# Expert biases kept in PSUM, an earlier turn of the job plan, and other places for the last normalisations and scatters

## What was changed

The four sums of biases stay in PSUM and are added from there; the copies to `bias_all` are gone. Rows and biases of the first four pure tiles are added in one instruction each, ahead of the loop. The plan is turned ahead of the last two pure outputs, where it was ahead of the last one, and the first mixed tile is turned ahead of the last pure output. ScalarE keeps that tile between the first two weight fetches. From tile 11 on, `finish` stands in the step of the tile's `moments`, behind the step's second `add`. A table says which scatters follow which deviation. Four small steps of the pure plan move by one unit of the attention.

```diff
-        bias_banks = (ps_s[1], ps_m)
+        bias_banks = (ps_s[0], ps_s[1], ps_m, ps_s[0])
...
-            def scattered(k):
-
-                return 0 if k < 2 else k - 1 if k < 7 else min(k, TILES)
+            SCATTERED = (0, 0, 1, 1, 2, 3, 4, 6, 7, 8, 9, 10, 12, 13, 14, 15, 16)
...
-                for t in range(scattered(k), scattered(k + 1)):
+                for t in range(SCATTERED[k], SCATTERED[k + 1]):
                     scatter(t)
...
             fetch(PURE_JOBS, pair[0])
+            keep_turned(PURE)
             fetch(PURE_JOBS + 1, pair[1])
             keep_sum(PURE - 1)
-            keep_turned(PURE)
...
-                    if u == COUNT_UNIT + 2:
-                        for link in range(13, 17):
-                            plan_pure(link)
...
+                    if u == COUNT_UNIT + 3:
+                        for link in range(13, 17):
+                            plan_pure(link)
...
-            def keep_biases(a, bank, made):
-
-                dve.wait_ge(bias_made, made)
-                v.tensor_copy(bias_all[:, 4 * a:4 * a + 4, :].rearrange("p t d -> p (t d)"), bank[:, 0:512]).then_inc(bias_ready, 1)
+            def bias_of(t):
+                return bias_banks[t // 4][:, P * (t % 4):P * (t % 4) + P]
 
             def base(t):
 
                 dve.wait_ge(rows_in[t], 16)
-                dve.wait_ge(bias_ready, 2)
-                v.tensor_tensor(acc[:, t, :], rows_all[:, t, 0:D], bias_all[:, t, :], ALU.add).then_inc(based, 1)
-
-            def base_pure(t):
-
-                dve.wait_ge(kept, t + 1)
-                dve.wait_ge(rows_in[t], 16)
-                v.tensor_tensor(acc[:, t, :], acc[:, t, :], rows_all[:, t, 0:D], ALU.add).then_inc(rows_added, 1)
-
-            def bias_pure(t):
-
-                dve.wait_ge(bias_ready, 3 if t < 4 else 1)
-                dve.wait_ge(rows_added, t + 1)
-                v.tensor_tensor(acc[:, t, :], acc[:, t, :], bias_all[:, t, :], ALU.add).then_inc(bias_added, 1)
+                dve.wait_ge(bias_made, 2 if t // 4 == 2 else 4)
+                v.tensor_tensor(acc[:, t, :], rows_all[:, t, 0:D], bias_of(t), ALU.add).then_inc(based, 1)
+
+            def rows_pure(first, last):
+
+                dve.wait_ge(kept, last)
+                for t in range(first, last):
+                    dve.wait_ge(rows_in[t], 16)
+                v.tensor_tensor(acc[:, first:last, :], acc[:, first:last, :], rows_all[:, first:last, 0:D], ALU.add).then_inc(rows_added, 1)
+
+            def bias_pure(first, last):
+
+                dve.wait_ge(bias_made, 4 if first else 2)
+                dve.wait_ge(rows_added, 2 if first else 1)
+                into = acc[:, first:last, :].rearrange("p t d -> p (t d)")
+                v.tensor_tensor(into, into, bias_banks[first // 4][:, 0:P * (last - first)], ALU.add).then_inc(bias_added, 1)
...
-            keep_biases(1, ps_s[1], 1)
-            keep_biases(3, ps_m, 2)
+            PROMPT = 11
+
+            rows_pure(0, 4)
+            bias_pure(0, 4)
             for u in range(PURE, STEPS):
...
                 if u == PURE:
-                    keep_biases(0, ps_s[0], 3)
-                    base_pure(0)
+                    rows_pure(4, PURE)
                 if job_is(2 * u + 1):
                     hidden(2 * u + 1)
-                if u == PURE:
-                    bias_pure(0)
-                if 0 <= i - 1 < TILES:
+                if 0 < i <= PROMPT:
                     finish(i - 1)
                 if i < TILES:
                     moments(i)
-                if u == PURE + 1:
-                    keep_biases(2, ps_s[1], 4)
                 if u < TILES:
                     base(u)
-                if i + 1 < PURE:
-                    base_pure(i + 1)
-                    bias_pure(i + 1)
+                if u == PURE:
+                    bias_pure(4, PURE)
                 if first_add and job_is(2 * u - 1):
                     add(2 * u - 1, min(i + 1, MIXED), pair[1])
+                if PROMPT <= i < TILES:
+                    finish(i)
...
                 if j == PURE_JOBS - 1:
+                    turn_rows(PURE)
+                if j == PURE_JOBS - 2:
                     pe.wait_ge(weights_set, 1)
...
-            turn_rows(PURE)
             pe.wait_ge(b2_spread, 2)
             pe.wait_ge(weights_t_ready, 1)
-            pe.wait_ge(xt_all_ready, 3)
-            sum_biases(1, ps_s[1], 1)
-            sum_biases(3, ps_m, 2)
             pe.wait_ge(plan_ready, 1)
+            sum_biases(0)
+            sum_biases(2)
...
                 if u == PURE:
-                    sum_biases(0, ps_s[0], 3)
-                    pe.wait_ge(bias_ready, 1)
-                    sum_biases(2, ps_s[1], 4)
+                    pe.wait_ge(xt_all_ready, 3)
+                    pe.wait_ge(bias_added, 1)
+                    sum_biases(1)
+                    sum_biases(3)
```

More of the change, by code:

```diff
@@ L153, in build @@
         b2_by_tile = w_full[:, 0:4, :].rearrange("p a (b d) -> p (a b) d", d=D)
-        bias_all = w_full[:, 4:8, :].rearrange("p a (b d) -> p (a b) d", d=D)
         expert_weight = sb("expert_weight", [P, TILES, E])
@@ L293, in build @@
         hid_ready = [sem(f"hid_ready{i}") for i in range(2)]
-        b2_spread, weights_set, weights_turned, weights_t_ready, bias_made, bias_ready, based, rows_added, bias_added, added = (
+        b2_spread, weights_set, weights_turned, weights_t_ready, bias_made, based, rows_added, bias_added, added = (
             sem("b2_spread"), sem("weights_set"), sem("weights_turned"), sem("weights_t_ready"), sem("bias_made"),
-            sem("bias_ready"), sem("based"), sem("rows_added"), sem("bias_added"), sem("added"))
+            sem("based"), sem("rows_added"), sem("bias_added"), sem("added"))
         stats2_ready, mv2_ready, veps2_ready, rstd2_ready, y2_ready = (
@@ L1204, in moments @@
                 if t < PURE:
-                    dve.wait_ge(bias_added, t + 1)
+                    dve.wait_ge(bias_added, t // 4 + 1)
                 else:
@@ L1530, in turn_rows, with sum_biases @@
                 nc.tensor.transpose(ps_t[:, 0:P], rows_all[:, t, 0:D], ident[:]).then_inc(rows_turned, 1)
-            def sum_biases(a, bank, made):
+            def sum_biases(a):
                 part = HALVES[a // 2]
-                return nc.tensor.matmul(bank[:, 0:512], expert_weight_t[part, :],
+                nc.tensor.matmul(bias_banks[a][:, 0:512], expert_weight_t[part, :],
                                         b2_by_tile[part, 4 * a:4 * a + 4, :].rearrange("p t d -> p (t d)"),
```

## What the kernel has to compute

```python
# x: 2 x 1024 x 128, 16 heads of 64, 8 experts of 128 -> 512 -> 128
x = layernorm(x + attention(x, w_qkv, w_gate, w_out))       # causal linear attention, gated
h = mod(x_flat[:, :2].sum(axis=1).astype(int32), 8)
sel = stack([h, mod(h + 1, 8)], axis=1)                     # two neighbouring experts for each row
for e in range(8):
    w = any(sel == e, axis=1) / 2
    y = maximum(x_flat @ W1[e] + b1[e], 0) @ W2[e] + b2[e]
    acc += w[:, None] * y
x = layernorm(x + acc)
```

## The kernel as it stood

| | before |
|---|---|
| median of 3 runs | 330.11 us (329.92 to 330.69) |
| profiled execution, its own time | 331.11 us |
| span of its profile | 329.4 us |
| TensorE busy | 306.5 us, 93% |
| VectorE busy | 237.9 us, 72% |
| ScalarE busy | 198.2 us, 60% |
| GpSimd busy | 124.3 us, 38% |
| mean granted TensorE clock | 0.988 |

### Its profile

How to read it: one execution, slowest core, us unless ns; L and a number is a source line. 1 busy time by engine, 2 the same in 40 slices (tenths; PEclk the granted TensorE clock), 3 DMA queues, 4 the chain that set the end, 5 groups by cost and what they waited for, 6 DMA issues and landing times.

```text
span 329.4 us, 14541 instructions
## 1 busy us (share of the span) xinstructions
PE 306.5 (93%) x5853; PEld 286.0 (87%) x5853; DVE 237.9 (72%) x828; ACT 198.2 (60%) x459; POOL 124.3 (38%) x181
## 2 busy tenths in 40 slices
PE   3999999999999999999999999999999889999940
PEld 3789899989999999999999999988899579999940
DVE  3866568778777877878788787799767388777740
ACT  4856755665566565755666556664569766667510
POOL 2717121323223132331323313235554246745543
PEclk9999999999999999999999999999999999999995
DMA  6999500100010010001001000001101101100000
GB/s 205 313 314 375 216 13 4 34 3 20 5 34 20 2 38 2 20 18 20 21 2 36 18 5 21 2 18 29 26 27 26 27 8 35 41 28 16 28 18 16
DMA packets 11697, 17.32 MB, mean 53 GB/s; under 512 B 1488, under 2 KB 7792, under 8 KB 11120
## 3 DMA queue, kind: packets, MB, share of 16 engines
q1 hardware_dynamic: 10096, 13.22, 12.8%
q0 software_dynamic: 1536, 3.17, 3.2%
HBM read 10.05 MB, written 6.33 MB: 50 GB/s over the span
## 4 chain that ended last, share of the span: by engine, by line
PE 89%; issue 3%; DVE 2%; POOL 2%; ACT 2%; DMA 1%; POOLq 0%; ACTq 0%; SPq 0%; DVEq 0%
PE ps_p L1260 30%; PE ps_p L1492 10%; PE ps_m L1409 9%; PE ps_o L1512 9%; PE ps_o L1326 6%; PE ps_o L1339 5%; PE ps_s L1303 4%; PE ps_t L1403 4%; PE ps_t L1315 4%; PE ps_m L1355 2%; PE ps_t L1355 2%; POOL out_dram L552 1%; PE ps_s L1254 1%; DMA w_full<-in_L_attn_w_qkv_dram 1%; DVE expo L1190 1%
## 5 line engine op out<-in xcount | busy, mean ns | idle before, releaser
L451 POOL TENSOR_TENSOR og<-num,rden 128x512 f32<-128x512 f32 x32 | 33.6, 1049 | 126.7 <-DVE num L796 126.7
L582 ACT ACTIVATE expo<-ps_p 128x512 f32<-128x512 f32 x64 | 38.4, 600 | 51.4 <-PE ps_p L1260 51.4
L769 DVE SCALAR_TENSOR_TENSOR qk<-expo,relu 128x512 f32<-128x512 f32 x64 | 44.2, 708 | 15.0 <-ACT relu L583 14.8
L1260 PE MATMUL ps_p<-xt_hi,w_hi 128*128 128x256 f32 x128 | 40.4, 316 | 2.0 <-DVE w_lo L1033 2.0
L1492 PE MATMUL ps_p<-xt_all,w_now 128*128 (+1 forms) x312 | 41.4, 277 | 0.7 <-ACT xt_all L664 0.6
L1492 PEld LDWEIGHTS ps_p<-xt_all,w_now 128*128 128x128 f32 x312 | 37.8, 192 | 1.4 <-ACT w_now L657 0.8
L583 ACT ACTIVATE relu<-ps_p 128x512 f32<-128x512 f32 x64 | 38.6, 603 | 0.0
L1260 PE MATMUL ps_p<-xt_hi,w_lo 128*128 128x256 f32 x128 | 37.1, 290 | 0.0
L1260 PE MATMUL ps_p<-xt_lo,w_hi 128*128 128x256 f32 x128 | 37.0, 289 | 0.0
L588 ACT ACTIVATE v<-ps_p 128x512 f32<-128x512 f32 x32 | 19.2, 599 | 25.1 <-PE ps_p L1260 23.2
L1260 PE MATMUL ps_p<-w_hi,xt_hi 128*128 128x256 f32 (+1 forms) x96 | 33.5, 349 | 0.3 <-ACT relu L583 0.2
(11 more groups left out here) (211 smaller groups left out, 840.4 us busy)
## 6 DMA issues: line engine op xcount, KB each, us to landing
lots<-rows_all SPq DMA_DIRECT2D x4, 1032.0 KB, 10.4
w_tab<-in_L_ffn_W_dram SPq DMA_DIRECT2D x1, 2048.0 KB, 10.8
x_in<-in_L_attn_x_dram SPq DMA_DIRECT2D x8, 128.0 KB, 3.0
w_full<-in_L_attn_w_qkv_dram SPq DMA_DIRECT2D x8, 128.0 KB, 3.2
x_res<-in_L_attn_x_dram SPq DMA_DIRECT2D x16, 64.0 KB, 1.9
w_full<-in_L_attn_w_qkv_dram SPq DMA_DIRECT2D x2, 256.0 KB, 4.5
w_full<-in_L_attn_w_gate_dram SPq DMA_DIRECT2D x2, 256.0 KB, 4.8
wo<-in_L_attn_w_out_dram SPq DMA_DIRECT2D x1, 512.0 KB, 5.6
```

Source lines behind the costliest of these rows:

```text
L451: nc.gpsimd.tensor_tensor(og[:], num[:], rden[:].broadcast_to([P, 2 * LOT, HD]), ALU.mult).then_inc(og_ready, 1)
L582: nc.scalar.activation(expo[f % 2][:], ps_p[f % 2][:], ACT.Exp)
L769: nc.vector.scalar_tensor_tensor(qk[:, LOT * g + f, :, :, :].rearrange("p a b t -> p (a b t)"), expo[f % 2][:], 1.0, relu[f % 2][:], ALU.m ...
L1260: last = nc.tensor.matmul(dst, lhs, rhs, start=(i == 0), stop=(i == 2))
```

## Expected

TensorE was taken to bound the mixed jobs, with GpSimd's chain of deviation, finish and scatter setting the end. Gains of 1.0, 1.8 and 1.8 us sum to 4.6 us, so 325.5 us, between 324.0 and 327.4 us.

## Measured

The edit saved 1.4% of the run time.

The new kernel takes 325.99 us (median of 6 runs, 325.66 to 326.74) beside 330.51 us for the kernel before (6 runs, 329.92 to 331.64). The ratio is 0.9857 with a 95% interval of [0.9837, 0.9878]: faster by 4.5 us. The forecast was 325.5 us. The profiled execution took 326.48 us and its span is 324.5 us.

What follows compares the result with a forecast made beforehand.

Steps and rivals of the forecast that it cites:

- The entry: TensorE's 0.96 us idle before the first mixed tile: turning the plan one output earlier and keeping the tile sooner gains 1.0 us.
- The stall: First mixed jobs: without four copies and per-tile adds on VectorE, TensorE's 1.22 us stall and 0.6 us of gaps go: 1.8 us.
- The tail: Tiles 12 to 15: finishing tile 12 in its own step starts GpSimd's chain 1.8 us earlier, period 3.19 us kept: 1.8 us.
- The way it could have ended slower: Early finishes hold VectorE for GpSimd and delay TensorE's adds: five steps cost 5.5 us, giving 331.0 us; chance of slower 0.04.

## Looking back

### Why the prediction was right, and where its terms were off

The kernel got faster by 4.5 us (330.51 to 325.99 us; the forecast was 325.5 us) for the reason forecast: TensorE bounds the mixed jobs, and two waits ahead of its unbroken stretch and part of the chain behind it were taken away. The part ahead of the mixed jobs varies by 2.1 us between executions, so the traces are compared from the first output matmuls of a pure job on. Counted so, the new kernel's last scatter stands 4.65 us earlier, and that is 1.18 us at the entry to the mixed jobs, 2.47 us around the stall that followed, the main cause, and 1.00 us in the tail. The forecast was 1.0, 1.8 and 1.8 us, 4.6 us in all. Two terms were too small and one too large, and their errors cancelled: that the sum comes so close is luck.

**The entry.** The forecast was that VectorE's plan is ready early, that the turn can move by one output and about 0.9 us, and that TensorE's wait of 0.96 us goes. That held. VectorE took up the plan 0.88 us earlier. With the early plan alone on the kernel before, the first mixed input matmuls came 1.19 us earlier, and the time fell by 1.25 us, with a ratio of 0.9962 [0.9948, 0.9976]. The stall behind the entry stayed at 1.21 us there, so the two are separate causes.

**The stall: the largest part.** The forecast was that the relu of job 11 stands behind a copy of biases and a row add, and that this delay runs on into TensorE's stall of 1.22 us ahead of job 13's output; the four copies and the per-tile adds gone, VectorE would be ahead, and the stall and about 0.6 us of small gaps would go. That held: up to job 13's output 1.85 us came back, 1.39 us at the stall itself and 0.46 us in small gaps ahead of it, against 1.8 us. What was not in the sum is the restart. From job 13's output to the third group of eight matmuls behind it, TensorE took 3.32 us after the stall (271.22 to 274.54 us) and 2.79 us in the new kernel (267.96 to 270.75 us). These 0.53 us are most of the 0.62 us that came back between job 13's output and the input matmuls of the last job.

Order was a smaller part of the cause: with the relu moved to the front and all copies and adds kept, the stall fell from 1.22 to 0.83 us and the trace gained 0.75 us. The amount of work is another: with two copies and five adds put back on the new kernel's VectorE behind the relu, add 11 came 0.71 us later, TensorE was held 0.06 us and lost 0.44 us with the restart. What lies between these two is not separated; the waits between dependent adds, gone from the new kernel, are an estimated 0.6 us of it, and no run tried them alone. Add 11 started 10.83 us behind the first mixed inputs before and 8.34 us after, while TensorE wants its result at about 9.5 us, and what VectorE gains beyond that is slack.

**The tail: the step that failed.** The forecast was that the chain of deviation, finish and scatter starts about 1.8 us earlier relative to TensorE, and that its period of 3.19 us a tile stays. The first half held: tile 12's scatter moved from 1.69 us behind the start of the last input matmuls to 0.07 us ahead of it, by 1.76 us. The second did not: from tile 12's scatter to tile 13's it took 3.95 us, 0.76 us more than 3.19 us, and the gain is the difference, 1.00 us.

The reason is that GpSimd now comes for tile 13's moments before VectorE has them, and waits 0.82 us. Before, by the two traces, they were ready 1.38 us ahead of GpSimd (313.97 us, and 0.27 us until GpSimd can start, against 315.62 us). A chain that starts 1.76 us earlier uses this up, so about 0.4 us of wait could have been read from the rows of before. The other part is that the moments themselves came 0.41 us later relative to the last inputs (1.51 us behind their start, where it was 1.10 us). They stand behind the relu of job 37, which started 0.09 us behind the last inputs where it had been 0.59 us ahead. The finish of tile 12 now stands in front of add 34 and that relu and waits 0.53 us for GpSimd's rstd, and add 34 was then issued only 0.79 us behind the finish, where the like add a step earlier took 0.43 us. With the two copies and five adds put back, this longer gap did not stand there: the moments came 1.13 us behind the last inputs, GpSimd waited 0.46 us, the two scatters lay 3.59 us apart, and the last scatter came 9.87 us behind the last inputs, beside 10.25 us in the new kernel and 11.25 us before. With the late finish and the old scatters put back, the relu was on time again and the last scatter 1.04 us later; so the tail part is worth 1.0 us by the traces. The times (ratio 0.9909 [0.9889, 0.9929] against 0.9857 and 0.9860 for the new kernel) do not exclude more: by 0.9909 and 0.9860 the tail is worth 1.6 us, with 0.1 to 3.1 us allowed.

**The way it could have ended slower.** The forecast named finishes that hold VectorE for GpSimd behind two scatters, and so hold up TensorE. This happens, on a small scale: the first finishes of that kind wait 0.53 us each, and TensorE waits 0.29 and 0.49 us for adds just ahead of its last two outputs. The new table of scatters keeps it small. With the old scatters alone, tile 11's finish waited 1.94 us for GpSimd, TensorE waited up to 0.68 us, and the last scatter came 1.45 us later, so by the traces the early finish without the table would have been 0.41 us worse than no early finish. The times do not show this: 327.35 us with the old scatters alone and 327.93 us without the early finish too, with overlapping intervals.

What stays open: nothing in the profile says why add 34 was issued 0.79 us behind the finish before it. The gap is there in both executions of the new kernel that were traced, and is 0.80 us with the old scatters. Where seven more VectorE instructions ran, a gap of 0.44 us stood ahead of the add before it instead, where the new kernel has none, and that cost the tail nothing. The move of four small plan steps by one attention unit was not tried by itself; its effect would be ahead of the event from which the traces are compared.

### What to carry to other kernels

Where one engine runs without a gap, look for the last wait ahead of that stretch and follow it back through the engine that releases it: its program order, its work and its waits between dependent instructions all count, until its result comes as early as the busy engine can take it, and nothing counts beyond that. Leave some margin: a result that held TensorE for 0.06 us cost it 0.44 us with the restart. When a chain across engines is started earlier, ask at each link how long its inputs had been ready when it came for them (1.38 us here) and how much earlier it will come (1.76 us), and what else those inputs stand behind, for the period that was measured late in the chain need not hold when the chain starts among other work. Compare stages from an event near to them when the part ahead varies by more than the effect.

### What the runs showed of the hardware

An add of 128 columns in 32 bits with one input in PSUM took VectorE 280 to 288 ns (means by line), and 284 to 299 ns with both inputs in SBUF; with 512 columns it was 689 and 692 ns. Reading the biases from PSUM cost these adds nothing. The Trainium skill, VectorE: DVE Perf Modes, in its section "The TRN2 errata — SBUF-src ops pay a fixed extra latency per instruction", gives fixed terms of 58 cycles from SBUF and 120 from PSUM, by which the PSUM form would be dearer by an estimated 65 ns (62 cycles at the page's 0.96 GHz), if one input in PSUM counts as from PSUM; the measurements do not bear that out for this add, and they decide.

An add that waits for the add before it on VectorE started 0.39 to 0.41 us behind it, an independent one 0.20 us behind, both of 128 columns. So four dependent pairs of small adds cost more than one pair of wide ones: an estimated 2.4 us (four times 0.40 and 0.20 us) against 1.4 us, for the two adds over four tiles took 0.69 us each.

TensorE lost time behind a wait as well as in it. From the output that waited to the third group of eight matmuls behind it, it took 3.32 us after the stall of 1.22 us, and 3.16 us where the output was only 0.06 us late, against 2.79 us without either, all at a granted clock of 1.00. In the new kernel the weight loads of job 13's output started 0.11 us ahead of its matmuls (267.85 and 267.96 us); with the work put back both started at 268.65 us. Whether that is the whole reason was not tried.
